# Eight tiles' placement pulled ahead in four routing stages, with seven norm groups instead of five

## The edit

The norm groups of the routing stages become seven (4, 4, 8, 4, 4, 4 and 4 tiles); the mixer keeps the five old ones under the name `LN_MIX`. VectorE's routing becomes a straight list: three groups' statistics and scales, (outside stage 2) a fourth group's statistics, placement 0, and then a placement after each further one or two groups. ScalarE and TensorE finish turning, logits and turning back of pairs 0 to 3 before ScalarE normalises pair 4; `DEVIATION_PAIR` says before which pair ScalarE takes the root for groups 2 to 6. A pair's copy now stands one pair behind its norm instead of two. The counts of placement 0 stand behind the turning of pair 4, and those of later placements ahead of the next pair's turning. Removed lines are those of the functions above and are left out.

```diff
...
 GH = 3
 CONTEXT_KT = (4, 6, 8, 10, 12)
-LN_ALL = ((0, 4), (4, 12), (12, 20), (20, 28), (28, 32))
+LN_MIX = ((0, 4), (4, 12), (12, 20), (20, 28), (28, 32))
+LN_ALL = ((0, 4), (4, 8), (8, 16), (16, 20), (20, 24), (24, 28), (28, 32))
+DEVIATION_PAIR = {2: 4, 3: 7, 4: 9, 5: 11, 6: 14}
+FIRST = GROUP // 2
 LN_HALF = ((0, 4), (4, 8), (8, 12), (12, 16))
 LN_REST = ((16, 20), (20, 24), (24, 28), (28, 32))
-LN_BASE = {"route0": 0, "attn": 5, "route1": 13, "route2": 18, "mixer": 23, "route3": 28}
+LN_BASE = {"route0": 0, "attn": 7, "route1": 15, "route2": 22, "mixer": 29, "route3": 34}
 ADD_BASE = {"attn": 0, "route2": NT}
...
 def pe_route(k, r):
-    nc, s = k.nc, k.s
-    pairs, at, g0 = NT // 2, r * NT // 2, r * NG
-    wg = k.WG[0 if r < 2 else 1]
+    nc, s, pairs = k.nc, k.s, NT // 2
     if r == 0:
         nc.tensor.wait_ge(s.consts, 1)
         nc.tensor.wait_ge(s.gates_in, 48)
...
+    for n in range(pairs + 3):
+        if n < FIRST:
+            pe_turn(k, r, n)
+            if n >= 1:
+                pe_logits(k, r, n - 1)
+            if n >= 2:
+                pe_logits_back(k, r, n - 2)
+        elif n == FIRST:
+            pe_logits(k, r, n - 1)
+            pe_logits_back(k, r, n - 2)
+            pe_logits_back(k, r, n - 1)
+            pe_turn(k, r, n)
+            pe_count(k, r, 0)
+        else:
+            if n - 3 > FIRST and (n - 3) % FIRST == FIRST - 1:
+                pe_count(k, r, (n - 3) // FIRST)
+            if n < pairs:
+                pe_turn(k, r, n)
+            if n - 1 < pairs:
+                pe_logits(k, r, n - 1)
+            if FIRST <= n - 2 < pairs:
+                pe_logits_back(k, r, n - 2)
+def pe_turn(k, r, n):
+    nc, s = k.nc, k.s
+    nc.tensor.wait_ge(s.xn, r * NT + 2 * n + 2)
+    if n >= 3:
+        nc.tensor.wait_ge(s.xtr, r * NT // 2 + n - 2)
+    for i in range(2):
+        for c in range(KD):
+            ins = nc.tensor.transpose(k.bank[n % 3][:, (2 * c + i) * P:(2 * c + i + 1) * P],
+                                      k.XN[:, 2 * n + i, c * P:(c + 1) * P], k.IDENT[:, :])
+    ins.then_inc(s.turned, 1)
+def pe_logits(k, r, p):
+    nc, s, at = k.nc, k.s, r * NT // 2
+    nc.tensor.wait_ge(s.xtr, at + p + 1)
+    if p >= 2:
+        nc.tensor.wait_ge(s.lt, at + p - 1)
+    for c in range(KD):
+        ins = nc.tensor.matmul(k.bank[3 + p % 2][0:E, 0:2 * P], k.WG[0 if r < 2 else 1][:, c, :],
+                               k.XTR[:, p % 3, :, :, :].rearrange("p i k c -> p (i k c)")[:, c * 2 * P:(c + 1) * 2 * P],
+                               start=(c == 0), stop=(c == KD - 1))
+    ins.then_inc(s.logit, 1)
+def pe_logits_back(k, r, p):
+    nc, s, g0 = k.nc, k.s, r * NG
+    g = 2 * p // GROUP
+    nc.tensor.wait_ge(s.lt, r * NT // 2 + p + 1)
+    if 2 * p % GROUP == 0 and g >= 2:
+        nc.tensor.wait_ge(s.pos, g0 + g - 1)
+    for i in range(2):
+        t = (2 * p + i) % GROUP
+        ins = nc.tensor.transpose(k.bank[6 + g % 2][:, t * E:(t + 1) * E], k.LT[r][:, p % 3, i * P:(i + 1) * P],
+                                  k.IDENT[0:E, 0:E])
+    ins.then_inc(s.lgt, 1)
+def pe_count(k, r, g):
+    nc, s = k.nc, k.s
+    before = k.bank[5][:, 0:E * (GROUP + 1)].rearrange("p (e t) -> p e t", e=E)
+    nc.tensor.wait_ge(s.chosen, r * NG + g + 1)
+    nc.tensor.matmul(before, k.UTRI[:, :], k.CHOSEN[:, :, :], start=True, stop=False)
+    for q in range(1, GROUP + 1):
+        ins = nc.tensor.matmul(before[:, :, q:GROUP + 1], k.ONESB[:, :], k.CHOSEN[:, :, 0:GROUP + 1 - q],
+                               start=False, stop=(q == GROUP))
+    ins.then_inc(s.counted, 1)
 def act_route(k, r):
     nc, s = k.nc, k.s
     stage, n0 = f"route{r}", LN_BASE[f"route{r}"]
...
+    pairs = NT // 2
     if r == 0:
         nc.scalar.wait_ge(s.consts, 1)
     act_deviation(k, n0, *LN_ALL[0])
...
+    for n in range(pairs + 2):
+        if n == FIRST:
+            act_turned(k, r, n - 1)
+            act_logits(k, r, n - 2)
+            act_logits(k, r, n - 1)
+        for g, pair in DEVIATION_PAIR.items():
+            if pair == n and (g > 2 or r == 2):
+                act_deviation(k, n0 + g, *LN_ALL[g])
+        if n < pairs:
+            for g, (lo, hi) in enumerate(LN_ALL):
+                if lo == 2 * n:
+                    nc.scalar.wait_ge(s.scale, n0 + g + 1)
+            for t in (2 * n, 2 * n + 1):
+                act_normalise(k, t, k.XN[:, t, 0:D]).then_inc(s.xn, 1)
+        if n == 1:
+            act_deviation(k, n0 + 1, *LN_ALL[1])
+        if n == FIRST - 1 and r != 2:
+            act_deviation(k, n0 + 2, *LN_ALL[2])
+        if n != FIRST and 1 <= n <= pairs:
+            act_turned(k, r, n - 1)
+        if n >= 2 and n not in (FIRST, FIRST + 1):
+            act_logits(k, r, n - 2)
     if r < 2:
         nc.scalar.wait_ge(s.gaps, NG * (r + 1))
         nc.scalar.activation(k.GAPS[:, :, :], k.GAPS[:, :, :], ACT.Exp).then_inc(s.exps, 1)
+def act_turned(k, r, p):
+    nc, s, at = k.nc, k.s, r * NT // 2
+    nc.scalar.wait_ge(s.turned, at + p + 1)
+    if p >= 3:
+        nc.scalar.wait_ge(s.logit, at + p - 2)
+    nc.scalar.activation(k.XTR[:, p % 3, :, :, :].rearrange("p i k c -> p (i k c)"), k.bank[p % 3][:, :],
+                         ACT.Copy).then_inc(s.xtr, 1)
+def act_logits(k, r, p):
+    nc, s, at = k.nc, k.s, r * NT // 2
+    nc.scalar.wait_ge(s.logit, at + p + 1)
+    if p >= 3:
+        nc.scalar.wait_ge(s.lgt, at + p - 2)
+    if p == 0 and r:
+        nc.scalar.wait_ge(s.stage_end, 5 * (0, 2, 3, 5)[r])
+    nc.scalar.activation(k.LT[r][:, p % 3, :], k.bank[3 + p % 2][0:E, 0:2 * P], ACT.Copy).then_inc(s.lt, 1)
 def dve_route(k, r):
     nc, s = k.nc, k.s
     stage, n0 = f"route{r}", LN_BASE[f"route{r}"]
...
+    for g in range(3):
+        dve_statistics(k, stage, n0 + g, *LN_ALL[g])
+        dve_scale(k, n0 + g, *LN_ALL[g])
+    if r != 2:
+        dve_statistics(k, stage, n0 + 3, *LN_ALL[3])
+    if r == 0:
+        nc.vector.wait_ge(s.consts, 1)
+        nc.vector.wait_ge(s.gates_in, 48)
+    dve_place(k, r, 0)
+    if r == 2:
+        dve_statistics(k, stage, n0 + 3, *LN_ALL[3])
+    dve_scale(k, n0 + 3, *LN_ALL[3])
+    dve_statistics(k, stage, n0 + 4, *LN_ALL[4])
+    dve_scale(k, n0 + 4, *LN_ALL[4])
+    dve_place(k, r, 1)
+    dve_statistics(k, stage, n0 + 5, *LN_ALL[5])
+    dve_scale(k, n0 + 5, *LN_ALL[5])
+    dve_place(k, r, 2)
+    dve_statistics(k, stage, n0 + 6, *LN_ALL[6])
+    dve_scale(k, n0 + 6, *LN_ALL[6])
+    dve_place(k, r, 3)
     if r < 2:
         nc.vector.wait_ge(s.exps, r + 1)
         k.vs.step(nc.vector.tensor_reduce(k.r_den[:, :], k.GAPS[:, :, :], AX_X, ALU.add))
...
-    act_deviation(k, n0, *LN_ALL[0])
+    act_deviation(k, n0, *LN_MIX[0])
...
```

More of the change, by code:

```diff
@@ L383, in pe_route @@
         nc.tensor.wait_ge(s.gates_in, 48)
[L384 to L422, removed]
@@ L427, in act_route @@
     stage, n0 = f"route{r}", LN_BASE[f"route{r}"]
-    pairs, at = NT // 2, r * NT // 2
+    pairs = NT // 2
     if r == 0:
@@ L1578, in act_mixer @@
             for tile in range(4 * c, 4 * c + 4):
[L1579 to L1584, removed]
+                g = next(i for i, (lo, hi) in enumerate(LN_MIX) if lo <= tile < hi)
+                if g and tile == LN_MIX[g][1] - 2 and g + 1 < len(LN_MIX):
+                    act_deviation(k, n0 + g + 1, *LN_MIX[g + 1])
+                if tile == LN_MIX[1][0]:
+                    act_deviation(k, n0 + 1, *LN_MIX[1])
+                if tile == LN_MIX[g][0]:
                     nc.scalar.wait_ge(s.scale, n0 + g + 1)
@@ L1622, in dve_mixer @@
     nc.vector.wait_ge(s.stage_end, 5 * 4)
-    dve_statistics(k, "mixer", n0, *LN_ALL[0])
-    dve_scale(k, n0, *LN_ALL[0])
+    dve_statistics(k, "mixer", n0, *LN_MIX[0])
+    dve_scale(k, n0, *LN_MIX[0])
     for n in range(NC + 2):
         for tile in range(4 * n, 4 * n + 4) if n < NC else ():
[L1627 to L1632, removed]
+            g = next(i for i, (lo, hi) in enumerate(LN_MIX) if lo <= tile < hi)
+            if g + 1 < len(LN_MIX):
+                if tile == LN_MIX[g][0]:
+                    dve_statistics(k, "mixer", n0 + g + 1, *LN_MIX[g + 1])
+                if tile == LN_MIX[g][1] - 2:
+                    dve_scale(k, n0 + g + 1, *LN_MIX[g + 1])
         c = n - 1
```

## The computation

```python
x = x + 0.5 * _L0_ffn_ref(_layernorm(x), wg, W, b)                  # routing stage 0
x = x + _L0_attn_ref(_layernorm(x), ...)
x = x + 0.5 * _L0_ffn_ref(_layernorm(x), wg, W, b)                  # routing stage 1
x = x + 0.5 * _L1_ffn_ref(_layernorm(x), Wg, bg, W1, b1, W2, b2)    # routing stage 2
x = x + _L1_attn_ref(_layernorm(x), ...)
x = x + 0.5 * _L1_ffn_ref(_layernorm(x), Wg, bg, W1, b1, W2, b2)    # routing stage 3

def _layernorm(x, axis=-1, eps=1e-05):
    m = jnp.mean(x, axis=axis, keepdims=True)
    v = jnp.var(x, axis=axis, keepdims=True)
    return (x - m) / jnp.sqrt(v + eps)

def _L0_ffn_ref(x, wg, W, b):
    ...
    logits = xt @ wg
    probs = jax.nn.softmax(logits, axis=-1)
    idx = jnp.argmax(probs, axis=-1)
    mask = jax.nn.one_hot(idx, Ee, dtype=xt.dtype)
    locations = jnp.cumsum(mask, axis=0) - mask
    mask = mask * (locations < C).astype(xt.dtype)
    ...
```

## Where the time went without the edit

| | |
|---|---|
| median of three runs (lowest to highest) | 1452.36 us (1451.23 to 1453.35) |
| the profiled execution's own time | 1454.75 us |
| its span | 1453.3 us |
| busy PE / DVE / ACT / POOL | 1126.7 / 942.0 / 825.9 / 317.8 us |
| L578 POOL DMA_INDIRECT (a tile's rows to their slots) | x128, 124.4 us busy, mean 972 ns |
| L367 ACT ACTIVATE (norm of a tile) | x128, 68.7 us busy, mean 587 ns |
| L340 DVE BATCH_NORM_STATS2 (a tile's statistics) | x192, 71.1 us busy, mean 417 ns |
| L400 PE MATMUL (logits) | x256, 78.4 us busy |

### Its profile

The page is one execution under the profiler, slowest core; times in us unless marked ns, Lnnn a source line. Parts: engine busy times, 40 slices in busy tenths (PEclk is TensorE's granted clock), DMA queues, the critical chain, the costliest instruction groups (busy, mean ns, idle before and its releaser), DMA issues. The chain is left out here.

```text
span 1453.3 us, 30176 instructions
## 1 busy us (share of the span) xinstructions
PE 1126.7 (78%) x12280; PEld 912.2 (63%) x12280; DVE 942.0 (65%) x1613; ACT 825.9 (57%) x961; POOL 317.8 (22%) x375
## 2 busy tenths in 40 slices
PE   5365689888999999989989896274639956975697
PEld 2153575578888897649888883153318953642697
DVE  4212656789999975579999996134735545763365
ACT  6211444689999933489999986123513325653232
POOL 4744001000000000100000002654262430227244
PEclk9788699999999999999999998697769987987799
DMA  8767300412112100012121203376133342003233
GB/s 258 286 207 228 111 1 0 183 40 83 76 73 89 60 1 1 5 58 89 60 89 66 84 31 112 107 229 199 53 125 96 118 134 73 1 4 130 87 121 99
DMA packets 84586, 140.59 MB, mean 97 GB/s; under 512 B 10574, under 2 KB 71246, under 8 KB 79950
## 3 DMA queue, kind: packets, MB, share of 16 engines
q1 hardware_dynamic: 70276, 102.15, 21.6%
q0 software_dynamic: 13056, 35.87, 6.8%
q10 hardware_dynamic: 1120, 0.66, 0.2%
HBM read 86.62 MB, written 56.27 MB: 98 GB/s over the span
## 5 line engine op out<-in xcount | busy, mean ns | idle before, releaser
L1284 ACT ACTIVATE b_signs<-b_q_everywhere,normed 128x2048 bf16<-128x2048 f32 x224 | 429.2, 1991 | 24.5 <-PE banks L1171 23.3
L1171 PE MATMUL banks<-b_value_parts,b_signs 128*128 128x102 bf16 x8192 | 392.7, 208 | 40.4 <-DVE b_signs L1459 38.0
L1171 PEld LDWEIGHTS banks<-b_value_parts,b_signs 128*128 128x128 bf16 x8192 | 375.9, 97 | 60.2 <-DVE b_signs L1459 50.0
L1459 DVE TENSOR_SCALAR b_signs<-b_q_everywhere,normed 128x2048 bf16<-128x2048 f32 x288 | 350.7, 1277 | 8.3 <-PE banks L1171 8.3
L578 POOL DMA_INDIRECT moe_slots<-normed,slot_of_token x128 | 124.4, 972 | 39.2 <-issue 33.8
L1511 POOL MEMSET b_value_parts<- 128x256 bf16 x2 | 2.7, 1326 | 449.4 <-PE banks L1044 449.4
L391 PE MATMUL banks<-identity,normed 128*128 128x128 f32 x256 | 52.0, 340 | 54.3 <-ACT normed L367 54.3
L340 DVE BATCH_NORM_STATS2 ln_stats<-residual 128x6 f32<-128x256 f32 x192 | 71.1, 417 | 19.3 <-SPq L1703 10.6
L400 PE MATMUL banks<-normed_T,wg 128*8 128x256 f32 x256 | 78.4, 437 | 0.0
L391 PEld LDWEIGHTS banks<-identity,normed 128*128 128x128 f32 x256 | 33.9, 169 | 63.7 <-ACT normed L367 49.5
L367 ACT ACTIVATE normed<-residual,ln_shift,ln_rstd 128x256 f32<-128x256 f32 x128 | 68.7, 587 | 4.2 <-DVE ln_shift L362 4.2
(11 more groups left out here) (279 smaller groups left out, 2329.1 us busy)
## 6 DMA issues: line engine op xcount, KB each, us to landing
b_q_everywhere<-q_rows SPq DMA_DIRECT2D x32, 1024.0 KB, 4.6
normed<-expert_rows SPq DMA_DIRECT2D x6, 1024.0 KB, 10.3
d_rows<-moe_slots SPq DMA_DIRECT2D x40, 129.5 KB, 2.2
f_rows<-moe_slots SPq DMA_DIRECT2D x40, 129.5 KB, 2.2
moe_slots<-a_empty SPq DMA_DIRECT2D x8, 518.0 KB, 9.3
a_rows<-moe_slots SPq DMA_DIRECT2D x16, 259.0 KB, 3.2
moe_empty_slots<-a_empty SPq DMA_DIRECT2D x8, 518.0 KB, 5.3
moe_slots<-moe_empty_slots SPq DMA_DIRECT2D x1, 4144.0 KB
```

Of the source, the lines that this page charges most:

```text
L1171: ins = nc.tensor.matmul(banks[qt // QPB][:, qt % QPB * VP:(qt % QPB + 1) * VP], t.SG[:, (hh * TB + kt) % RING, qt * P:(qt + 1) * P], t.VO ...
L1284: nc.scalar.activation(t.SG[:, g % RING, :], t.QB[:, hh % 2, :], ACT.Sign, bias=t.NKT[:, kt, hh % H:hh % H + 1]).then_inc(s.sign_a, 1)
L1459: nc.vector.tensor_scalar(t.SG[:, g % RING, :], t.QB[:, hh % 2, :], t.KTM[:, kt, hh % H:hh % H + 1], 2.0, ALU.is_gt, ALU.mult).then_inc(s. ...
```

## Expected

Each routing stage was taken to be bound by GpSimd's 32 sends, shortening only as the fourth placement's sends start earlier. Stages 0 to 3 summed 0 - 2.5 + 0.5 - 2.5 from 1452.36 to 1447.9 us; predicted 1448.0, range 1443.5 to 1454.

## Measured

About level: a run takes 0.24% more time than it did.

| | before | changed |
|---|---|---|
| median, 39 runs each | 1452.56 us | 1456.57 us |
| lowest to highest | 1447.04 to 1458.85 us | 1448.75 to 1461.66 us |
| ratio to before | | 1.0024, 95% interval 1.0014 to 1.0035 |
| profiled execution: own time, span | 1454.75, 1453.3 us | 1452.22, 1451.0 us |

The changed kernel is slower by about 3.5 us (0.0024 of 1452.56). The traced execution of it happened to be one of its fastest, 4.3 us under its median, so its span must not be set against the other one; what the trace is good for is the distances inside a stage.

A forecast was written before the change was run, and what follows sets the result against it.

The forecast's parts named there:

- the forecast's sum: Changes for stages 0 to 3: 0 - 2.5 + 0.5 - 2.5, so 4.5 us less than 1452.36 us.
- Stage 0 gains nothing: Stage 0: no gain, since GpSimd's first copy at 32.33 us waited for DMA emptying the slots, not for VectorE.
- The first slots of stage 1: Stage 1: first slots 5.5 to 6 us earlier, with less of ScalarE's work ahead; stage 2's first placement 10 us earlier.
- The fourth placement decides: Routing stages: a stage gets shorter only by as much as the fourth placement's sends start earlier.
- a chain through VectorE, ScalarE and TensorE: Later placements, stage 1: statistics, root, scale, norm, logits, turning back, placement take 12 to 13 us, against 10.55 of sends.
- that chain: Stage 2, between placements: 14 us, nearly 15 for the first, against 10.55 of sends; 0 gained or 1 us lost.
- the strongest way to the other side: TensorE slow after longer waits: 1.5 us per placement, stages 1 and 3 gain nothing, 1456 us; slower by over 0.2%: 0.12.
- the ring: Stage 2, statistics after one placement through to the next placement: 14 us, nearly 15 for the first, against 10.55 of sends.
- head start of 10 us: Stage 2: 12 tiles less stand ahead of the first placement, so it comes 10 us earlier.
- Stages 1 and 3 gain 2 to 3 us each: Stages 1 and 3: 2 to 3 of stage 1's 6 us stay at the fourth placement; stage 3 again 2 to 3.

## Review

### Why the prediction was wrong

The forecast was 1448.0 us (1443.5 to 1454.0), faster by 4.5 us; the kernel takes 1456.57 us against 1452.56, slower by about 3.5 us (ratio 1.0024, interval 1.0014 to 1.0035). The main cause is stage 2 of the routing, where each later placement waits for statistics that VectorE takes only after the placement before it: the fourth for those of its own tiles, the second and third because ScalarE's order puts the next group's root ahead of a pair that they need. GpSimd's copies that begin the placements' sends then stand 14.9, 15.3 and 16.5 us apart, against 10.6 us of sends, and the fourth comes 66 us after the stage's start in place of 62.3 to 63.0. With stage 2 alone changed the kernel is slower by 0.30% (interval 0.13 to 0.48%), as much as with the whole change; with stage 2 alone put back no loss can be measured (ratio 1.0008, 0.9992 to 1.0024); and with the same statistics moved into VectorE's waits ahead of the placements the fourth copy comes at 56.7 us and the kernel is faster than before (0.9983, 0.9967 to 0.9999).

Two terms of the forecast's sum failed. Stage 2 was put at a loss of 0.5 us and made one of 3 to 4 us in the traces, 4.4 us by the run with it alone changed. Stages 1 and 3 were put at a gain of 5 us, and the run with stage 2 put back shows none; that is the larger part of the miss.

Point by point:

- *Stage 0 gains nothing, since its first sends wait for a DMA that empties the slots.* Right: the first copy stands at 32.45 us against 32.33, again released by that DMA.
- *The first slots of stage 1 come 5.5 to 6 us earlier, those of stage 2 10 us.* Right: 5.9 and 10.3 us.
- *The fourth placement decides, and the later ones go at the pace of a chain through VectorE, ScalarE and TensorE, not of the sends.* Right as a mechanism. Moving the statistics ahead of the placements breaks the chain: with that done in all stages the distances in stage 1 became 10.7, 10.5 and 10.5 us, and the kernel took 1447.29 us beside 1458.82 for the kernel before (ratio 0.9914, 0.9887 to 0.9942). Moving ScalarE's roots instead was not tried.
- *In stage 2 that chain takes 14 us, nearly 15 for the first, so nothing or 1 us is lost.* This is the term that was mis-sized. The first distance was 14.9 us, as estimated, but the next two were 15.3 and 16.5 us, and the fourth copy came at 65.7 to 66.8 us in place of 62.3 to 63.0, 3 to 4 us late. The sum had nothing in it for slow work of TensorE after a wait; that stood in the forecast only as the strongest way to the other side. After its waits of 3.7 and 6.8 us in this ring four logits matmuls took 1.88 us in place of 1.03, and the turning of a pair 1.12 in place of 0.66, at a mean granted clock of 0.50 (the lower of its two levels, 1.2 GHz) against 0.95 in the stretch between. With useless matmuls put into the first of these waits the clock was full and the distance 13.6 us, near the 14 of the forecast. For the last distance an estimate from the slow rows, 2.1 us too long together, leaves 14.4 of 16.5 us. With 20.1 us to the first placement and 14.9 to the second the fourth copy would then come at 63.0 us, as in the kernel before. So by this estimate the ring uses up the whole head start of 10 us, as forecast, and TensorE's slow stretches in it make the loss. Of the Trainium skill the page "TensorE: Matmul & The Clock Gate", section "Part 1: The HAM clock gate", says that the array runs at 1.2 GHz when it has been idle and at 2.4 GHz when kept busy. The trace agrees in kind, with durations 1.7 and 1.8 times as long.
- *Stages 1 and 3 gain 2 to 3 us each at the fourth placement, and the whole kernel as much.* Wrong in the time. With stages 0, 1 and 3 changed and stage 2 as before, the ratio was 1.0008 (0.9992 to 1.0024), no gain. In stage 1 the fourth copy was early by 0.9 to 3.2 us in all five traces of this order. In stage 3 it was 50.4 to 50.5 us after the start in three traces and 54.1 to 54.2 in two, against 53.0 and 53.8 in the old order. The late form differs from the early one by low-clock stretches of TensorE alone (1.88 us for logits that took 1.03 in the other trace, granted clock 0.81 against 0.88). In the old order TensorE had such stretches too, but after the first placement of a stage GpSimd hardly waited for slots (0.7 us once, in stage 2), so they didn't delay its sends; in the new order they end in its waits. Stage 2 shows it too: its mean granted clock was lower in the old order (0.71 against 0.77, from 1011 to 1075 us), and yet its fourth copy came earlier.
- *The other side: TensorE's low clock after the longer waits brings it to 1456 us.* This came true in time and in kind, at 1456.57 us; a chance of 12% was too little for a mechanism that the kernel before showed (there the four logits matmuls of 1.75 us began 3.4 us after the end of a wait of 1.8 us). Low clock alone is no sufficient cause, though: with TensorE kept busy in one of the waits the logits took 1.03 us, the placements still stood 13.6 us apart against 10.6 of sends, and the kernel was not measurably faster (1.0019 against 1.0024). It takes the ring, in which nothing hides it.

What stays open is where the gain of stages 1 and 3 went. The traces of stages 1 and 3 show the fourth copies on average 2.0 and 1.5 us early, while the timed runs show no gain; the traces of the changed orders happened mostly to be executions faster than their medians (in four of five, by 2.4 to 7 us), so they may show fewer low-clock stretches than is usual. That the clock takes all of it was not shown. The traces say more on where it is lost. From the start of stage 1 to that of stage 2 the five traces of the new order take 130.8 to 134.1 us, against 135.9 and 135.5 in the old: there about 3 us are kept. From the start of stage 3 to the end of the kernel they take 167.2 to 168.7 us in three traces and 173.0 and 173.7 in the two late ones, against 169.3 and 169.7: there nothing is gained on average. The work behind the fourth copy of stage 3, the same in all kernels, took 116.6 to 119.6 us after the new order and 115.9 and 116.3 after the old; why was not tried.

### What to carry to other kernels

An earlier first item shortens a chain of equal steps only if every later item is ready within the pace of the consumer: work out the ring from one item's end to the next item's readiness (here statistics, root, norm, logits, placement; count what an engine's order puts into it, not only what the item needs) and hold it against the consumer's pace (here 10.6 us), at the clock that an engine has after the waits of that ring, not at its best. If a producer waits in that ring, put its work for the item after next into the wait; here that alone turned a loss of 0.3% into a gain of 0.9%. And slack ahead of a consumer is not waste: here it hid an uneven clock.

### What the runs showed that I had not expected

- The same order of instructions took 50.5 or 54.1 us to the fourth placement of stage 3, at granted clocks of 0.88 and 0.81. Some single executions so differ by as much as the change under study.
- Useless matmuls were put into two of TensorE's waits in stage 2. 30 of 2.61 us with 1.51 us of idle time behind them were followed by full speed; 55 of 4.86 us with 2.05 us of idle time behind them were followed by a first logits group at 1.88 us. To fill most of a wait didn't keep the clock up in every case; one trace of each does not show why.
- In stage 1 of the kernel with all statistics moved, the first send of expert results came 4.1 us earlier than in the changed kernel (69.7 against 73.8 us after the stage's start), but the last one only 0.2 us (124.7 against 124.9). These are single traces. What is gained in stage 1's routing can be given back in its experts' work; by what, was not tried.
